# Scores of two halves issued in turns, and a context that arrives with features on the partitions

**Profile.** How to read it: one execution, slowest core, us unless ns; L and a number is a source line. 1 busy time by engine, 2 the same in 40 slices (tenths; PEclk the granted TensorE clock), 3 DMA queues, 4 the chain that set the end, 5 groups by cost and what they waited for, 6 DMA issues and landing times. The chain is left out here.

```text
span 1943.2 us, 36039 instructions
## 1 busy us (share of the span) xinstructions
PE 1776.6 (91%) x12048; PEld 1320.5 (68%) x12048; DVE 1182.0 (61%) x1875; ACT 1115.8 (57%) x2845; POOL 859.5 (44%) x662
## 2 busy tenths in 40 slices
PE   4589898889888599999999999999999889999998
PEld 3467677667666477777777777777777655555555
DVE  6356566565653555655455555655456587778876
ACT  2456555656553365566555655566556556666664
POOL 0226335245242154454445544554445326666664
PEclk9679999999889899999999999999999999999999
DMA  6122222222222211102011111102010111111102
GB/s 230 55 90 88 91 81 90 82 89 77 77 88 98 65 33 44 44 14 62 22 43 43 41 34 43 43 11 59 27 43 23 44 55 39 44 43 39 42 0 87
DMA packets 101541, 112.99 MB, mean 58 GB/s; under 512 B 11968, under 2 KB 69952, under 8 KB 100800
## 3 DMA queue, kind: packets, MB, share of 16 engines
q1 hardware_dynamic: 96448, 110.18, 18.1%
q10 hardware_dynamic: 4992, 1.48, 0.3%
HBM read 87.52 MB, written 24.12 MB: 57 GB/s over the span
## 5 line engine op out<-in xcount | busy, mean ns | idle before, releaser
L1406 ACT ACTIVATE pr_x<-psX,mx_x 128x64 f32<-128x64 f32 x512 | 152.8, 325 | 220.5 <-DVE mx_x L1483 220.5
L1447 POOL TENSOR_TENSOR pr_x<-pr_x,rinv_x 128x512 f32<-128x512 f32 x64 | 66.8, 1044 | 401.8 <-DVE rinv_x L1489 401.8
L114 PE MATMUL psX<-xtx_h,wq_h 128*128 128x512 f32 x512 | 213.7, 417 | 3.9 <-issue 3.9
L1438 POOL TENSOR_TENSOR swx<-swx,sinx 128x512 f32<-128x512 f32 x128 | 173.4, 1355 | 92.4 <-ACT swx L1389 90.7
L114 PE MATMUL psX<-wo_h,ot_h 128*128 128x512 f32 x512 | 205.9, 402 | 0.0
L116 PE MATMUL psX<-xtx_h,wq_l 128*128 128x512 f32 x512 | 201.4, 393 | 0.0
L115 PE MATMUL psX<-xtx_l,wq_h 128*128 128x512 f32 x512 | 201.4, 393 | 0.0
L115 PE MATMUL psX<-wo_l,ot_h 128*128 128x512 f32 x512 | 199.8, 390 | 0.0
L116 PE MATMUL psX<-wo_h,ot_l 128*128 128x512 f32 x512 | 199.3, 389 | 0.0
L1441 POOL TENSOR_TENSOR t1x<-t1x,swx 128x512 f32<-128x512 f32 x128 | 179.9, 1405 | 18.7 <-POOL swx L1438 0.4
L1649 PE MATMUL psF<-xtf_h,wgu 128*128 128x512 f16 x448 | 171.1, 382 | 10.4 <-ACT gate_a L1694 3.8
(11 more groups left out here) (208 smaller groups left out, 4985.3 us busy)
## 6 DMA issues: line engine op xcount, KB each, us to landing
w_raw<-in_wv SPq DMA_DIRECT2D x32, 256.0 KB, 3.3
w_raw<-in_wk SPq DMA_DIRECT2D x32, 256.0 KB, 2.9
v_scratch<-v_out SPq DMA_DIRECT2D x32, 256.0 KB, 3.1
k_scratch<-k_out SPq DMA_DIRECT2D x32, 256.0 KB, 2.5
stage_x<-in_wq SPq DMA_DIRECT2D x32, 256.0 KB, 2.7
k_x<-k_scratch SPq DMA_DIRECT2D x32, 256.0 KB, 3.3
v_x<-v_scratch SPq DMA_DIRECT2D x32, 256.0 KB, 3.4
stage_x<-in_wo SPq DMA_DIRECT2D x32, 256.0 KB, 2.7
```

The lines of the kernel that those rows point to most:

```text
L114: nc.tensor.matmul(out, wh, xh, start=first, stop=False)
L1406: last = nc.scalar.activation(pr[:, o:o + S], psS[n][:, c * S:(c + 1) * S], ACT.Exp, bias=mx[:, n * 8 + c:n * 8 + c + 1], accum_out=sums[: ...
L1438: nc.gpsimd.tensor_tensor(sw[:, o:o + GT], sw[:, o:o + GT], sinx[:, c:c + GT], ALU.mult).then_inc(s_t2.sem, 1)
```

**Old kernel.**

| | before |
|---|---|
| time, median of 3 | 1945.87 us (1944.3 to 1949.35) |
| profiled execution | 1945.02 us, span 1943.2 us |
| PE busy (matmul) | 1776.6 us, 91% |
| DVE, ACT, POOL busy | 1182.0, 1115.8, 859.5 us |
| granted TensorE clock, mean | 0.958 |
| matmul instructions | 12048 |

**Computes.**

```python
# x, ctx: 32 batches x 64 tokens x 512 features, float32
x = x + self_attention(layernorm(x))            # 32 query heads, 8 key/value heads of 16 features, rope, causal
x = x + cross_attention(layernorm(x), ctx, ctx) # k = ctx @ Wk, v = ctx @ Wv: 8 heads of 128 features each, rope on k
x = x + ffn(layernorm(x))                       # int4 weights with group scales

# self attention, the part whose scores the change touches
scores = einsum("bqhd,bkhd->bhqk", q, k) * SM_SCALE
scores = where(mask, scores, finfo.min)         # causal, 64 x 64 per batch and head
probs  = softmax(scores)
out    = einsum("bhqk,bkhd->bqhd", probs, v) @ w_dense.T + b_dense
```

**Modification.** Three things. (1) The scores of both halves of a pair of units are computed in one step, every second step: each matmul of 64 rows of the lower half is followed by its twin on the upper half, into the other bank. Both banks have to be free then. The causal mask constant is stored four times over, so that its matmul reads runs of 256 elements. (2) The context is handed to the kernel transposed, so that it lands features first; the 16 `ct` uses of `psQ`, with 64 transposes, are gone, and the two parts are made from SBUF. Every value and key projection waits for the last of a group's four pieces. (3) The steps of `PROJ`, `KEY`, `VALUE`, of the context and of the weight splits are moved.

```diff
         wv_l = at("wv_l", HIGH + 38, [KT * P], F32R)
         cos_a = at("cos_a", HIGH + 40, [S], F32)
         sin_a = at("sin_a", HIGH + 40.25, [S], F32)
-        causal_b = at("causal_b", HIGH + 40.5, [S], BF16)
+        causal_b = at("causal_b", HIGH + 55.5, [4 * S], BF16)
         bd_row = at("bd_row", HIGH + 41, [D], F32)
 
 
...
                             nc.vector.bn_stats(stats[:, 6 * t:6 * t + 6], xr(t)).then_inc(dve.sem, 1)
                 v.wait_ge(mask_in.sem, 32)
                 nc.vector.tensor_copy(ident_b[:, :], ident[:, :])
-                nc.vector.tensor_scalar(causal_b[:, :], causal[:, :], 0.0, FILL_X, ALU.is_equal, ALU.mult)
+                nc.vector.tensor_scalar(causal_b[:, :].rearrange("p (c k) -> p c k", k=S),
+                                        causal[:, :].rearrange("p (c k) -> p c k", c=1).to_broadcast([P, 4, S]),
+                                        0.0, FILL_X, ALU.is_equal, ALU.mult)
                 nc.vector.tensor_scalar(mask_b[:, :], mask_i[:, :], 0.0, FILL_X, ALU.is_equal, ALU.mult).then_inc(sind.sem, 1)
                 for t in range(TILES):
                     v.wait_ge(dve.sem, t + 1)
...
         w_hi, w_lo = sig("k_w_hi", 16), sig("k_w_lo", 16)
         c_in = [sig(f"ctx_in{r}", 2, 16) for r in range(2)]
         cs_in = sig("cs_in", 1, 16)
-        x_cp, x_ch, x_cl = sig("k_ctxT_psum", 4), sig("k_ctxT_hi", 4), sig("k_ctxT_lo", 4)
+        x_ch, x_cl = sig("k_ctx_hi", 4), sig("k_ctx_lo", 4)
         k_p, k_sw, k_t1, k_t2, k_r = sig("k_psum", 8), sig("k_swapped", 8), sig("k_cos_term", 8), sig("k_sin_term", 8), sig("k_roped", 8)
         k_h, k_l = sig("k_hi", 8), sig("k_lo", 8)
         k_out = [sig(f"k_stored{r}", 4, 16) for r in range(2)]
...
 
         UNITS, FIRST = 16, 6
 
-        LN, LN_T = (-10, -10, -9, -8), (-10, -9, -8, -7)
-        PROJ = (-6, -6, -2, 2, 6)
+        LN, LN_T = (-10, -10, -9, -8), (-10, -9, -9, -8)
+        PROJ = (-6, -6, -3, 1, 5)
         SPREAD = (-3, -1, 3, 7)
         V, V_TURN = (-5,), (0,)
-        CT = (1, 3, 4, 5)
-        KEY = (7, 8, 9, 10, 12, 13, 14, 15)
-        VALUE = (5, 6, 7, 8, 12, 13, 15, 16)
-        SPLIT = (1, 2, 3, 4, 5, 6, 8, 9, 9, 10, 10, 11, 11, 12, 13, 14)
+        CT = (1, 1, 2, 2)
+        KEY = (6, 7, 8, 9, 11, 12, 14, 15)
+        VALUE = (3, 4, 5, 6, 12, 13, 14, 16)
+        SPLIT = (1, 1, 2, 2, 3, 4, 7, 8, 8, 9, 9, 10, 10, 11, 12, 13)
         CHUNK = [("v", 0, k) for k in range(KT)] + [("k", n) for n in range(4)]
         CHUNK += [("v", 1, k) for k in range(KT)] + [("k", n) for n in range(4, 8)]
         steps = []
...
             put("w", SPLIT)
             unit("dense_out", 17, 4)
             put("lnT_out", LN_T, 1)
-            put("ct_out", CT, 1)
+            put("ct_out", CT)
 
             unit("turn", 1)
             unit("pv", 2)
-            unit("score", -1)
+            unit("score", -1, 8, 2)
             unit("norm", 3, 8, 2)
 
             unit("y_out", 18, 4)
...
             put("cv_out", VALUE, 1)
             put("ck_out", KEY, 1)
             put("v_out", V, 1)
+            put("rope_lo_rest", PROJ, 4)
             put("proj_out", PROJ, 1)
             put("rope_hi", PROJ, 2)
             put("rope_lo", PROJ, 3)
-            put("rope_lo_rest", PROJ, 4)
             put("spread", SPREAD)
             put("cs", (1,))
 
             unit("dense", 16, 4)
             unit("y", 17, 4)
             put("lnT", LN_T)
-            put("ct", CT)
-            put("ct_next", (2, 4, 6, 6))
+            put("ct_next", (1, 1, 6, 6))
             put("v_turn", V_TURN)
             put("cv", VALUE)
             put("ck", KEY)
             put("v", V)
             put("proj", PROJ)
 
-        USES = ("lnT", "v", "v_turn", "proj", "dense", "y", "ct", "ck", "cv")
+        USES = ("lnT", "v", "v_turn", "proj", "dense", "y", "ck", "cv")
         uses = [x for x in steps if x[0] in USES]
-        assert len(uses) % 3 == 0 and all(ahead == 1 for _, _, ahead in uses[-3:]), (len(uses), uses[-3:])
 
         def turn_steps(i):
 
...
 
         def readers(kind):
             return {"lnT": [s_xl], "v": [s_v32], "v_turn": [s_vl], "proj": [s_t1], "dense": [s_cl],
-                    "y": [s_xr], "ct": [x_cl], "ck": [k_t1], "cv": [v_s]}[kind]
+                    "y": [s_xr], "ck": [k_t1], "cv": [v_s]}[kind]
 
         class Products:
 
...
                 n, turn = uses.index(use) - 3, self.turn
                 while n >= 0 and uses[n] not in self.run:
                     n -= 3
-                if n < 0:
-                    n, turn = max(k for k in range(len(uses)) if k % 3 == n % 3), turn - 1
-                kind, event, ahead = uses[n]
-                return [(signal.sem, signal.at(turn + ahead, event)) for signal in readers(kind)]
+                if n >= 0:
+                    kind, event, ahead = uses[n]
+                    return [(signal.sem, signal.at(turn + ahead, event)) for signal in readers(kind)]
+
+
+                same = [use for k, use in enumerate(uses) if k % 3 == n % 3]
+                old = {same[-1], [use for use in same if use[2] == 1][-1]}
+                return [(signal.sem, signal.at(turn - 1 + ahead, event)) for kind, event, ahead in sorted(old) for signal in readers(kind)]
 
         def program(eng, step, before_last=lambda: None):
 
...
                     sp.dma_start(raw_of(c).rearrange("p (k n) -> p k n", k=KT),
                                  io["wk"].rearrange("(k p) n -> p k n", p=P)[:, :, n * P:(n + 1) * P]).then_inc(w_in[c % 2].sem, 16)
 
-            def load_ctx(tile, t):
-                sp.dma_start(cin[:, t * D:(t + 1) * D], io["ctx"][bass.ds(tile * P, P), :]).then_inc(c_in[t].sem, 16)
+            def load_ctx(i, k, more=0):
+                sp.dma_start(cin[:, k % 2 * GT:(k % 2 + 1) * GT], io["ctx"][k * P:(k + 1) * P, bass.ds(i * GT + more * GT, GT)]).then_inc(c_in[k % 2].sem, 16)
 
             sp.wait_ge(m["cs_out"].sem, m["cs_out"].at(0, 1))
             for c in range(2):
                 load_chunk(c)
-                load_ctx(c, c)
+                load_ctx(0, c)
 
             def step(i, kind, n, bank, use):
                 last = type(i) is int and i == GROUPS - 1
...
                         load_chunk((n + 2) % 16)
                 if kind == "ct_next":
                     if n < 2 or not last:
-                        sp.wait_ge(x_cp.sem, x_cp.at(i, n))
+                        sp.wait_ge(x_cl.sem, x_cl.at(i, n))
                         settle(sp, m)
-                        load_ctx(i * 4 + n + 2, n % 2)
+                        load_ctx(i, (n + 2) % 4, n // 2)
                 if kind == "spread":
                     if n == 0:
                         sp.wait_ge(s_kl.sem, s_kl.at(i, 0))
...
 
         @block.tensor
         def _(pe):
-            start(pe, s_xp, s_vp, s_vt, s_qp, s_S, s_T, s_O, s_cp, s_Y, x_cp, k_p, v_p)
+            start(pe, s_xp, s_vp, s_vt, s_qp, s_S, s_T, s_O, s_cp, s_Y, k_p, v_p)
 
             def step(i, kind, n, bank, use):
                 if kind in USES:
...
                                       xt_h[:, k * GT:(k + 1) * GT], xt_l[:, k * GT:(k + 1) * GT], k == 0, k == KT - 1)
                     last.then_inc(s_qp.sem, 1)
                 if kind == "score":
-                    j, u, g = n // 4, n // 2 % 2, n % 2
-                    rows = slice(g * 64, (g + 1) * 64)
-                    if n % 4 == 0:
+                    j, u = n // 2, n % 2
+                    if u == 0:
                         pe.wait_ge(s_ql.sem, s_ql.at(i, j))
                         pe.wait_ge(s_ka[j % 2].sem, s_ka[j % 2].at(i, j // 2))
-                    if g == 0:
-                        pe.wait_ge(s_exp.sem, s_exp.back(i, n, 2))
-                    else:
-                        pe.wait_ge(s_sub.sem, s_sub.back(i, n // 2, 1))
-                    cm = m["causal_b"][:, :].rearrange("p (c k) -> p c k", c=1).to_broadcast([P, 8, S])
-                    nc.tensor.matmul(psS[g][:, :], m["ident_b"][:, :], cm, start=True, stop=False)
+                    pe.wait_ge(s_exp.sem, s_exp.back(i, 2 * n, 2))
+                    pe.wait_ge(s_sub.sem, s_sub.back(i, n, 1))
+                    cm = m["causal_b"][:, :].rearrange("p (x k) -> p x k", x=1).to_broadcast([P, 2, 4 * S])
+                    for g in range(2):
+                        nc.tensor.matmul(psS[g][:, :], m["ident_b"][:, :], cm, start=True, stop=False)
                     for t in range(2):
                         for hp in range(2):
                             for b in range(2):
                                 q = j % 2 * 2048 + ((2 * u + t) * 2 + b) * HPG * S + 2 * hp * S
                                 kk = j % 2 * 2 * GT + (2 * u + t) * P + b * S
-                                last = split3(nc, psS[g][:, COL(t, hp, b):COL(t, hp, b) + S],
-                                              qm_h[rows, q:q + P], qm_l[rows, q:q + P],
-                                              ka[rows, kk:kk + S], ka[rows, kk + GT:kk + GT + S],
```

(29 more changed lines are left out.)

**Outcome.** The edit hardly moved the run time (+0.29%).

The changed kernel takes 1952.79 us against 1947.01 us (medians of 7 runs each, measured anew side by side): ratio 1.0029, 95% interval 1.0020 to 1.0038. It is slower by 0.3%, where 1922 us was forecast. The profiled execution took 1950.56 us.

What follows compares the result with a forecast made beforehand. TensorE was taken as the fullest but not the only limit. Transposes 7 us, overlapping scores up to 22 and fewer matmul changes 3 made 32 us at most; three quarters, 24 us, gave 1922 us, 1906 to 1938 in 8 of 10 cases.

Steps and rivals of the forecast that it cites:

- The step that failed: Where the change acts: two-projection steps follow TensorE's pace, others a ScalarE and VectorE chain, so saved matmul time counts mostly.
- the discount: Over the whole change: three quarters of at most 32 us saved matmul time counted, 24 us.
- The twins on the two halves of the rows overlap: Score matmuls: a pair of units takes about 0.7 us in place of 1.4, 32 pairs, up to 22 us.
- 25 us in the sum: Paired scores: up to 22 us from overlap, and perhaps 3 us from one change less between matmul kinds per pair.
- The context's transposes: Context load on TensorE: 0.44 us each, 16 times, 7 us removed for certain.
- the value products' 0.013 us each: Value products, 17 columns: their pace means issue and weight load allow twice the score matmuls' rate of 0.029 us.
- The idle time "as before": Whole kernel: idle time taken as otherwise unchanged when counting the 24 us gain.
- The new places: Moved projections: they fill steps that had none but leave step 2 empty; no separate size given.
- The waits that were named as the danger: Pair waits for its step's subtraction, first value projection for all four context pieces; 1 to 2 us a group.
- The forecast's worst case: Twins don't overlap, context and score waits stall TensorE some 4 us a group beyond returns: near 1955 us; slower 0.09.

**Why the prediction was wrong.**

The forecast took 32 us of matmul time off, let three quarters of it, 24 us, arrive, and so came to 1922 us. Measured were 1952.8 us against 1947.0 us. A change within 0.3% either way had been given a chance of 0.07.

**The main cause.** In most steps of the stage that was changed, the pace is set by a loop of ScalarE and VectorE in their program order: maximum, exponent, a row of copies, the key's term, the low parts of the queries (what a value has beyond its high part), next maximum. TensorE is busy 85% of the time beside it (495.9 of 580.7 us) but seldom the one that the loop waits for. The number that shows it: with two of three score matmuls left out, 29.5 us of TensorE time, and no wait changed, the kernel took 1944.0 us against 1946.65 us, a ratio of 0.9986 (0.9971 to 1.0001). The counterpart: with the low parts of the queries made earlier in the step, in idle time of VectorE, and no work taken from any engine, it took 1910.5 us against 1946.3 us, a ratio of 0.9813.

**The step that failed** was the sentence that in steps with two heavy projections the work follows TensorE's pace. It rested on busy shares, 40.5 and 46.0 of 50 us against some 30 us of the other two engines, and in another stretch PE is busy even 28.8 of 30 us. But from the first to the fourth of four exponents of ACT in that stretch it is 23.99 us in the kernel before, 23.97 us with paired scores, and 23.98 us with two of three score matmuls gone. An engine that fills its time next to a slightly slower loop looks the same as a limit. From this step followed the discount: three quarters of the saved matmul time were to arrive; of pairing's 31 us, 4 to 5 us arrived (ratio 0.9975, interval 0.9960 to 0.9991, with the pairing alone). The Trainium skill, "Perfetto Trace Analysis", section "Identifying the Most-Contended Engine", says that the engine with the highest occupancy is the one to improve first. It also warns that matmul busy time is a poor measure for TensorE, and takes the busy share of the weight loads instead. Either share, 91% and 68% of the span before, puts TensorE ahead of VectorE's 61%; the measurement decides against taking it as the limit here.

**What was right.** The twins on the two halves of the rows overlap: 48 matmuls of 64 columns take 0.70 us, as 24 did. The Trainium skill, "TensorE: Matmul & The Clock Gate", section "Part 3: Packing small matmuls — row/col tiling", says that matmuls in different rows of the array run at the same time; the trace agrees. The term was even too small: with the mask, 0.96 us per pair and 31 us in all, against 25 us in the sum. The context's transposes are gone as counted, 7 us. The forecast read the value products' 0.013 us each as room in issue and weight load. In the kernel these matmuls already use both halves, one batch in rows 0 to 63 and one in rows 64 to 127, so that row was itself a sight of the overlap.

**The idle time "as before"** was the sum's second assumption, and it is where the saving reappeared: PE's idle time in the stage went from 84.8 us to 119.2 us.

**The clock took more.** In the changed kernel, PE after two waits shortly behind one another, of 0.95 and 2.73 us:

```profile
407.30 0.79 PE L114 MATMUL psA<-wvx_h,ctx_h 128*128 128x512 f32 x1 [2.73 <-DVE t1a L912]
407.88 0.63 PE L115 MATMUL psA<-wvx_l,ctx_h 128*128 128x512 f32 x1
```

The next 512-column matmuls follow each other at 0.43 us in place of 0.23 us, the 1.2 GHz level. In the stage 146 did so instead of 111, 7 us. The forecast had no term for the clock. Where TensorE is not what the others wait for, this costs nothing by itself, but in one step of each group it is. With the context's layout changed alone the kernel became slower, 1950.2 us, ratio 1.0024 (1.0014 to 1.0034), with 7 us less to do. There 152 matmuls ran at the slow pace, and in one step of the second, third and fourth group ScalarE waited 1.9, 2.1 and 3.3 us longer for TensorE, and the step took just that much longer. What makes TensorE late there was not isolated: before it, PE stood 2.2 us waiting for nothing that the profile shows (twice), or 4.6 us for a copy of ScalarE (once).

**The new places cost some 8 us** instead of returning idle time: the changed kernel with the projections, their weight splits, the context's splits, the layer norm's transposes and the rest of the queries' low parts back in their old places took 1943.1 us, ratio 0.9986, against 1.0029. The forecast had them neutral. Which of these moves costs the 8 us was not separated. The trace of the changed kernel names the waits: PE waits 24.4 us (14.0 us before) for the key's term and 12.7 us for the query's term on VectorE. Both free one of the three banks that the projections share. One reading, argued and not tested, is that with the 16 uses of the transposes gone the bank that a projection takes was last used more recently, often in the step just before.

**The waits that were named as the danger** came: PE waits 16.8 us for the subtraction ahead of a pair's mask. Since a kernel without pairs loses its matmul saving just as well, they are not the main cause. That they cost a few us of their own isn't excluded.

**The forecast's worst case was added up wrong.** Stalls of 4 us in each of four groups beyond what is returned are 16 us, which would end near 1962 us and not near 1955 us. The measured time is close to the lower number, but not by that way, since the twins did overlap.

So the 0.3%, 6 us, is by the ratios: 5 us gained by the pairing, 5 us lost by the context's layout, 8 us lost by the places, and an interplay of 2 us that the runs, each known to 2 to 3 us, can't resolve.

**What to carry to other kernels.**

Before shortening the busiest engine, look for the loop that sets the pace: take one operation that comes once per step on each other engine, such as the exponent here, and see whether its waits name the engine that is to be shortened. A cheap test is to leave matmuls out and time it; if the spacing of that operation stays the same, the engine is not the limit there. Do this step by step, since one step of a group can still wait for the engine that the rest doesn't wait for. On an engine that works in program order, an operation that nothing in the loop needs still lengthens the loop if it stands between two that do (9.24 us against 6.86 us from maximum to maximum here). Put it where that engine waits anyway, which here gave 36 us for a change of two lines in a list.

**What the runs showed of the hardware that was not expected.**

- 48 matmuls of 64 rows by 64 columns, alternating between the two halves of the rows and between two PSUM banks, take 0.70 us, 0.0146 us each with their weight loads, half of the 0.029 us that they take in one half.
- Two mask matmuls behind one another take 0.54 us and then the scores start; one took 0.32 us. Of the 0.96 us per pair some 0.70 us come from the overlap and 0.10 us from the masks; the rest, 0.16 us, is not broken down, though the pair has one change less between kinds of matmul.
- Taking work from TensorE can lower its clock: leaving out 29.5 us of score matmuls raised the 512-column matmuls at the slow pace from 111 to 143, and the mean granted clock of the profiled execution went from 0.958 to 0.954. It need not: with the scores paired, 31 us less, they were 115, at 0.959.
